# Fused linear attention and FFN on eight cores: reciprocal roots, weight splitting and turning of v rearranged

## The edit

- The reciprocal roots of the q and k norms (128x64 values per group) are no longer a `pow` on GpSimd but 12 small VectorE instructions: an integer first guess and three Newton steps, issued after the taps of steps 22 and 38.
- The low parts of the `W_out` blocks move from VectorE to GpSimd; `norm_w` is no longer multiplied into them but into y, as it is read from PSUM after transposition (ScalarE's high part and VectorE's low part, both of which read it already).
- v tiles of the heads stage are transposed into the PSUM bank of their own tile instead of one shared bank; heads 16 and 17 make no v tile, heads 20 and 21 do. The turn is issued before `apply_mix`.
- Group 1's solve takes scratch in PSUM rather than in group 0's `dec`, starts at head 0 and does 5 pieces a head (before: head 2, 6 pieces). VectorE scales y from head 12 on (before: 18).
- The positions of weight loads, z products and GpSimd's fillers are moved. With `WHOLE = 0` all output heads keep the three matmuls, and the code for `WHOLES` is inactive.

```diff
-TILE_AT = {j: j - NB for j in range(NB, NVH)}
+TILE_HEADS = (0, 1, 2, 3, 4, 5, 6, 7, 8, 9, 10, 11, 12, 13, 14, 15, 18, 19, 20, 21)
+TILE_AT = {NB + n: h for n, h in enumerate(TILE_HEADS)}
...
+NORM_OPS, ROOT_GUESS = 12, float(0x5F3759DF - (1 << 22) - (1 << 30))
+NORMS_AT = (22, 38)
...
 V_TURN = 1
-SCALE_ON_ACT = 18
+WHOLE = 0
+WHOLE_AT = -2
+SCALE_ON_ACT = 12
 TWO_Y_BANKS = 22
-Z_PAIRS = {t: (t % 4 == 0) if t < N_QK - 2 else 4 for t in range(Z_FROM, EARLY, 2)}
...
+Z_COUNTS = (1, 1, 1, 0, 1, 0, 1, 0, 0, 0, 1, 0, 1, 4, 4, 4, 4, 4, 4, 4)
+Z_MID = 0
+Z_AHEAD, V_AHEAD = 4.5, 3.5
+Z_PAIRS = {Z_FROM + 2 * n: c for n, c in enumerate(Z_COUNTS)}
...
-SOLVE_FROM, SOLVE_A_TAP, SOLVE_A_HEAD = N_QK - 2, 2, 6
-SECOND_FROM = 2
+UP_AT, UP_STEP = 19, 1.2
+SOLVE_FROM = 30
+SOLVE_A_TAP = 2
+SOLVE_A_HEAD = 5
+SECOND_FROM = 0
 W2_AT = EARLY + 20
-GATES_OUT, GATES_IN = 10, 12
-PRODUCTS_IN = 8.2
-DIFFERENCES_AT, PREPARE_AT, BETAS_AT, EXCHANGES = 16, (22, N_QK + 6), EARLY - 1, (EARLY + 1, EARLY + 18)
-DECAYS_AT = 22
+GATES_OUT, GATES_IN = 9, 11
+PRODUCTS_IN = (8.7, 7.9)
+DIFFERENCES_AT = 14
+PREPARE_AT = (22, 39)
+BETAS_AT = 43.3
+EXCHANGES = (45, 62)
+FIRST_FILL = 4500
+DECAYS_AT = 24
...
-    s += [(N_QK + 2 * p - LOOK if p < NB // 2 else EARLY + TILE_AT[2 * p] - 2.8, ("v", p)) for p in range(NVH // 2)]
-    s += [(max(Z_AFTER[NQ * g] - 4.5, Z_AFTER[NQ * (g - 1) - 1] + 0.8 if g > 1 else 0) + k / 10, ("z", g, k))
+    s += [(N_QK + 2 * p - LOOK if p < NB // 2 else EARLY + TILE_AT[2 * p] - V_AHEAD, ("v", p)) for p in range(NVH // 2)]
+    s += [(max(Z_AFTER[NQ * g] - Z_AHEAD, Z_AFTER[NQ * (g - 1) - 1] + 0.8 if g > 1 else 0) + k / 10, ("z", g, k))
...
-    s += [(EARLY + GH + 2 + i + 0.7, ("up" if i < 4 else "lin", i % 4)) for i in range(8)]
+    s += [(EARLY + UP_AT + UP_STEP * i + 0.7, ("up" if i < 4 else "lin", i % 4)) for i in range(8)]
...
-            return (low_dve, DVE_LOW.index(b) + 1) if b in DVE_LOW else (low_pool, POOL_LOW.index(b) + 1)
+            return low_pool, AT[b] + 1
...
-            tmp = (dec_t[0][:, :, :, :].rearrange("p v s t -> p (v s t)") if g else psW[1])[:, 0:NV * r * n].rearrange("p (v s t) -> p v s t", v=NV, s=r)
+            tmp = (psW[1], psT[0])[g][:, 0:NV * r * n].rearrange("p (v s t) -> p v s t", v=NV, s=r)
...
+        def v_bank(v):
+            return psT[v % 2] if v < NB else tile_banks[BANK_OF[N_QK + v]]
...
-            others += [(2 * k + PRODUCTS_IN, (k,), load_products) for k in range(NKH)]
+            others += [(2 * k + PRODUCTS_IN[k >= NKH - 2], (k,), load_products) for k in range(NKH)]
...
-            def squares(g):
-                pool.wait_ge(ld_prods[g], 16 * GK)
-                diag = prods_t[g][:, 0:(T - 1) * (RW + 1) + 1:RW + 1]
-                pool.tensor_scalar(norm_sq[:, g, 0, :], diag, 1e-24, None, ALU.max).then_inc(norms_set, 1)
-                pool.tensor_scalar(norm_sq[:, g, 1, :], prods_t[g][:, 2 * T:2 * T + (T - 1) * (RW + 1) + 1:RW + 1], 1e-24, None, ALU.max).then_inc(norms_set, 1)
-
-            def norms(g):
-
-                pool.wait_ge(norms_set, 2 * (g + 1))
-                link(pool.tensor_tensor(inv_norm[:, g], norm_sq[:, g], half[:, 0:1].unsqueeze(2).broadcast_to([P, 2, T]),
-                                        ALU.pow))
-
             def scale_q(g, h):
+                if h == 0:
+                    pool.wait_ge(norms_set, NORM_OPS * (g + 1))
+                    pool.wait_ge(ld_prods[g], 16 * GK)
...
-                return ([(2500, lambda: squares(g)), (1500, lambda: norms(g))]
-                        + [(1200, lambda h=h: scale_q(g, h)) for h in range(2)]
+                return ([(1200, lambda h=h: scale_q(g, h)) for h in range(2)]
...
-            run(prepare(0), [next_low] * 5, 3500)
+            run(prepare(0), [next_low] * 5, FIRST_FILL)
             lows_till(PREPARE_AT[1])
             pool.wait_ge(prep_set, 1)
             pool.memset(mix[1][:, :, TH:T, 0:TH], 0.0).then_inc(mix_zero, 1)
-            run(prepare(1), [next_low] * 3, 3500)
+            run(prepare(1), [low_before_heads] * 4, SECOND_FILL)
...
-                    pe.wait_ge(conv_done, BANK_BEFORE[t] + 1)
+                    if BANK_BEFORE[t] < EARLY:
+                        pe.wait_ge(conv_done, BANK_BEFORE[t] + 1)
+                    else:
+                        pe.wait_ge(v_tok, BANK_BEFORE[t] - N_QK + 1)
...
-                if not early:
-                    pe.wait_ge(v_tok, v)
-                ps = psT[v % 2] if early else psT[0]
+                ps = v_bank(v)
...
+                if h - V_TURN in TILE_OF:
+                    turn_v(TILE_OF[h - V_TURN])
                 if h < NVH:
                     apply_mix(h)
-                if h - V_TURN in TILE_OF:
-                    turn_v(TILE_OF[h - V_TURN])
...
-                act.activation(parts_of(b)[0], raw_of(b), ACT.Copy,
-                               scale=nw[:, 0:1] if b[0] == "o" else 1.0).then_inc(w_high, 1)
+                act.activation(parts_of(b)[0], raw_of(b), ACT.Copy).then_inc(w_high, 1)
...
-                act.activation(y_hi[:, h % 2, :], y_bank(h)[:, :], ACT.Copy).then_inc(y_high, 1)
+                to = y_hi[:, h % 2, :].bitcast(F32) if h < WHOLE else y_hi[:, h % 2, :]
+                act.activation(to, y_bank(h)[:, :], ACT.Copy, scale=nw[:, 0:1]).then_inc(y_high, 1)
...
+                        if g:
+                            dve.wait_ge(v_tok, NB)
+                        else:
+                            dve.wait_ge(conv_done, SCRATCH_FREE)
...
+            def norms(g):
+
+                dve.wait_ge(ld_prods[g], 16 * GK)
+                h_, y, t = norm_sq[:, :, :], inv_norm[:, g], root_tmp[:, :, :]
+                for a in range(2):
+                    first = a * 2 * T
+                    dve.tensor_scalar(norm_sq[:, a, :], prods_t[g][:, first:first + (T - 1) * (RW + 1) + 1:RW + 1], 1e-24, -0.5,
+                                      ALU.max, ALU.mult).then_inc(norms_set, 1)
+                dve.wait_ge(norms_set, NORM_OPS * g + 2)
+                dve.tensor_scalar(y.bitcast(I32), h_.bitcast(I32), -0.5, ROOT_GUESS, ALU.mult, ALU.add).then_inc(norms_set, 1)
+                for n in range(3):
+                    dve.wait_ge(norms_set, NORM_OPS * g + 3 * n + 3)
+                    dve.tensor_tensor(t, y, y, ALU.mult).then_inc(norms_set, 1)
+                    dve.wait_ge(norms_set, NORM_OPS * g + 3 * n + 4)
+                    dve.tensor_tensor(t, t, h_, ALU.mult).then_inc(norms_set, 1)
+                    dve.wait_ge(norms_set, NORM_OPS * g + 3 * n + 5)
+                    dve.scalar_tensor_tensor(y, t, 1.5, y, ALU.add, ALU.mult).then_inc(norms_set, 1)
...
-                dve.tensor_tensor(y_lo[:, h % 2, :], y_bank(h)[:, :], y_hi[:, h % 2, :].bitcast(F32), ALU.subtract).then_inc(y_low, 1)
+                dve.scalar_tensor_tensor(y_lo[:, h % 2, :], y_bank(h)[:, :], nw[:, 0:1], y_hi[:, h % 2, :].bitcast(F32), ALU.mult,
+                                         ALU.subtract).then_inc(y_low, 1)
...
+                if t in NORMS_AT:
+                    norms(NORMS_AT.index(t))
...
-                work += [lambda: lows_till(EARLY + h - 0.5)]
```

More of the change, by code:

```diff
@@ L56 @@
 WARMUP = 4
+SECOND_FILL = 2800
+FILL_LIMIT = 42
+NORM_OPS, ROOT_GUESS = 12, float(0x5F3759DF - (1 << 22) - (1 << 30))
+NORMS_AT = (22, 38)
 V_TURN = 1
-SCALE_ON_ACT = 18
+WHOLE = 0
+WHOLE_AT = -2
+SCALE_ON_ACT = 12
 TWO_Y_BANKS = 22
-Z_PAIRS = {t: (t % 4 == 0) if t < N_QK - 2 else 4 for t in range(Z_FROM, EARLY, 2)}
+Z_COUNTS = (1, 1, 1, 0, 1, 0, 1, 0, 0, 0, 1, 0, 1, 4, 4, 4, 4, 4, 4, 4)
+Z_MID = 0
+Z_AHEAD, V_AHEAD = 4.5, 3.5
+Z_PAIRS = {Z_FROM + 2 * n: c for n, c in enumerate(Z_COUNTS)}
 Z_AFTER = [t for t in sorted(Z_PAIRS) for _ in range(Z_PAIRS[t])][:NZ]
-SOLVE_FROM, SOLVE_A_TAP, SOLVE_A_HEAD = N_QK - 2, 2, 6
-SECOND_FROM = 2
-W2_AT = EARLY + 20
-GATES_OUT, GATES_IN = 10, 12
-PRODUCTS_IN = 8.2
-DIFFERENCES_AT, PREPARE_AT, BETAS_AT, EXCHANGES = 16, (22, N_QK + 6), EARLY - 1, (EARLY + 1, EARLY + 18)
-DECAYS_AT = 22
+UP_AT, UP_STEP = 19, 1.2
[3 more added lines that the diff above has]
+SECOND_FROM = 0
+W2_AT = EARLY + 20
+GATES_OUT, GATES_IN = 9, 11
[6 more added lines that the diff above has]
+DECAYS_AT = 24
 BANK_OF, BANK_BEFORE = [], []
@@ L96 @@
 STREAM = weight_stream()
+WHOLES = [("o", p) for p in range(WHOLE // 2)]
+ORDER = [b for _, b in STREAM]
+STREAM = [x for x in STREAM if x[1] not in WHOLES]
 BLOCKS = [b for _, b in STREAM]
@@ L109, in slot_of @@
     return b[1] % TSLOTS
-RINGED = [b for b in BLOCKS if b[0] in ("qk", "v", "z", "o", "cond")]
+RINGED = [b for b in ORDER if b[0] in ("qk", "v", "z", "o", "cond")]
 BEFORE = {}
@@ L117 @@
     _last[slot_of(_b)] = _b
-POOL_LOW = [b for b in BLOCKS if b[0] != "o"]
-DVE_LOW = [b for b in BLOCKS if b[0] == "o"]
 def build_program(nc, x_tok, x_feat, cond_idx, itok_ad, cond_w, w_qk, w_v, w_z, w_o, w_ab, taps, gate_col, norm_w,
@@ L170, in build_program @@
         gk = sb("gk", [P, NG, 2, NV, T])
-        norm_sq = sb("norm_sq", [P, NG, 2, T])
```

(73 more changed lines are left out.)

## The program it belongs to

```python
qkv = x @ W_qkv.T;  z = x @ W_z.T;  beta = sigmoid(x @ W_b.T)
g = -exp(A_log) * softplus(x @ W_a.T + dt_bias);  decay = exp(g)
conv = silu(four-tap causal convolution of qkv along t)      # 16 q/k heads, 32 v heads, 128 wide
q, k = l2norm(q), l2norm(k)                                  # a / max(sqrt(sum(a*a)), 1e-12)
for t in range(32):
    state = state * decay[t]
    delta = (v[t] - k[t] @ state) * beta[t]
    state = state + outer(k[t], delta)
    o[t] = q[t] @ state
y = o * silu(z)
y = y * rsqrt(mean(y * y, axis=-1) + 1e-6) * norm_w          # norm_w: one number for each of 128 columns
out = y @ W_out.T                                            # 32 heads x 128 -> 256
```

## The kernel as it stood

| what | before |
|---|---|
| median of three runs | 414.06 us |
| profiled execution, its own time | 412.76 us |
| its span, slowest core (core 5) | 411.0 us |
| spans of the eight cores | 402.9 to 411.0 us |
| granted TensorE clock, median of die 0 / die 1 | 0.941 / 0.887 |
| busy: PE / DVE / ACT / POOL | 347.7 / 291.4 / 248.6 / 187.7 us |
| chain that ended last: PE / DVE / POOL / ACT | 37% / 27% / 14% / 11% of the span |
| DVE idle ahead of the first product of the solve (L309), until POOL's `dec` (L527) | 14.3 us |

### Its profile

The page is one execution under the profiler, slowest core; times in us unless marked ns, Lnnn a source line. Parts: engine busy times, 40 slices in busy tenths (PEclk is TensorE's granted clock), DMA queues, the critical chain, the costliest instruction groups (busy, mean ns, idle before and its releaser), DMA issues.

```text
span 411.0 us, 8561 instructions; the slowest of 8 cores (402.9 to 411.0 us)
## 1 busy us (share of the span) xinstructions
PE 347.7 (85%) x3286; PEld 268.0 (65%) x3286; DVE 291.4 (71%) x457; ACT 248.6 (61%) x660; POOL 187.7 (46%) x157
## 2 busy tenths in 40 slices
PE   6796997798459979949989787779998999678996
PEld 3575775576347758737767565657776776456884
DVE  1497795665079898853599999998878789954122
ACT  2589586887134556505687666679997876432321
POOL 5552227789970445992733222323326565200232
PEclk9898998988677888868887888999999999989999
DMA  4610867756243425064111011108352332000001
GB/s 105 182 53 22 153 134 143 145 127 160 70 121 65 101 61 122 2 160 120 53 53 52 1 53 52 28 27 229 81 187 78 102 83 100 0 2 0 2 1 51
DMA packets 41016, 33.72 MB, mean 82 GB/s; under 512 B 29136, under 2 KB 30224, under 8 KB 40592
## 3 DMA queue, kind: packets, MB, share of 16 engines
q1 hardware_dynamic: 32400, 29.97, 28.7%
q10 hardware_dynamic: 8448, 3.15, 3.3%
q0 software_dynamic: 128, 0.07, 0.1%
HBM read 27.28 MB, written 5.90 MB: 81 GB/s over the span
## 4 chain that ended last, share of the span: by engine, by line
PE 37%; DVE 27%; POOL 14%; ACT 11%; issue 5%; DMA 4%; ACTq 1%; DVEq 0%; POOLq 0%
PE psW L627 9%; PE psT L627 7%; PE psP L627 6%; PE psO L627 6%; DVE conv L1041 6%; POOL inv_norm L493 5%; DVE mix L311 4%; DVE dec L309 4%; POOL wlo L455 4%; DMA raw<-in_w_qk 3%; DVE ybuf L1127 3%; DVE y_lo L1137 3%; DVE wlo L1063 2%; PE psO L708 2%; ACT conv L882 2%
## 5 line engine op out<-in xcount | busy, mean ns | idle before, releaser
L1041 DVE SCALAR_TENSOR_TENSOR conv<-psP,taps_all,conv 128x496 f32<-128x496 f32 (+1 forms) x135 | 92.5, 710 | 28.8 <-ACT conv L882 28.1
L455 POOL TENSOR_TENSOR wlo<-raw,whi 128x512 fp32r<-128x512 f32 x50 | 66.5, 1340 | 81.2 <-ACT whi L831 81.1
L543 POOL TENSOR_TENSOR rstd<-msq,half 128x4 f32<-128x4 f32 x32 | 35.0, 1094 | 87.7 <-ACT squares_of L926 87.7
L926 ACT ACTIVATE squares_of<-ybuf 128x129 f32<-128x129 f32 x128 | 38.2, 301 | 33.4 <-PE psT L722 30.2
L1041 DVE SCALAR_TENSOR_TENSOR conv<-psW,taps_all,conv 128x496 f32<-128x496 f32 (+2 forms) x57 | 37.6, 708 | 22.3 <-ACT conv L882 22.3
L627 PE MATMUL psP<-xhi,whi 128*128 128x512 f32 x94 | 41.1, 437 | 2.2 <-DVE xlo L1029 2.1
L627 PE MATMUL psP<-xhi,wlo 128*128 128x512 f32 x94 | 39.4, 420 | 0.0
L627 PE MATMUL psP<-xlo,whi 128*128 128x512 f32 x94 | 39.4, 419 | 0.0
L831 ACT ACTIVATE whi<-raw 128x512 fp32r<-128x512 f32 x50 | 30.0, 623 | 13.8 <-DMA raw<-in_w_qk 8.6
L708 PE MATMUL psO<-vtok,mixT 32*32 32x128 f32 x1024 | 36.2, 281 | 0.0
L722 PE MATMUL psT<-ident,ybuf 128*128 128x128 f32 x128 | 21.2, 291 | 17.3 <-DVE y_lo L1137 13.8
(11 more groups left out here) (145 smaller groups left out, 847.2 us busy)
## 6 DMA issues: line engine op xcount, KB each, us to landing
raw<-in_w_qk SPq DMA_DIRECT2D x16, 256.0 KB, 4.7
raw<-in_w_z SPq DMA_DIRECT2D x16, 256.0 KB, 3.9
raw<-in_w_v SPq DMA_DIRECT2D x16, 256.0 KB, 2.8
raw<-in_w_o SPq DMA_DIRECT2D x16, 256.0 KB, 3.2
prods_d<-rows ACTq DMA_DIRECT2D x16, 192.0 KB, 3.7
prods_t<-prods_d SPq DMA_DIRECT2D x16, 192.0 KB, 3.8
mix_d<-mix SPq DMA_DIRECT2D x4, 512.0 KB, 3.7
mixT<-mix_d SPq DMA_DIRECT2D x8, 256.0 KB, 5.8
```

Source lines behind the costliest of these rows:

```text
L455: pool.tensor_tensor(lo, raw_of(b), hi.bitcast(F32), ALU.subtract).then_inc(low_pool, 1)
L543: pool.tensor_tensor(rstd[:, h % 4, :], msq[:, h % 4, :], half[:, 0:NQ], ALU.pow).then_inc(rstd_ready, 1)
L926: act.activation(squares_of[:, q % 2, :], ybuf[:, h % YBUFS, q, :], ACT.Square, scale=HD ** -0.5, accum_out=msq[:, h % 4, q:q + 1]).then_i ...
L1041: dve.scalar_tensor_tensor(d, s, taps_all[:, t, TAPS - 1 - j:TAPS - j], d, ALU.mult, ALU.add).then_inc((tap_1, tap_2, conv_done)[j - 1], 1)
```

## Expected

GpSimd's pows were taken to hold up two places in the first stage, and VectorE to pace the heads' first half; 8 + 4 + 4 + 2 - 1 + 1 = 18 us off 414.1 gave 396 us, between 387 and 406.

## Measured

The kernel now needs 6.9% less time.

The changed kernel takes 385.4 us (median of 4 runs, 384.1 to 388.3). Its ratio to the kernel before is 0.931, with a 95% interval of 0.925 to 0.937. That is 28.6 us off 414.1, where 18 were forecast.

The account below looks back on a forecast made before the run.

Parts of the forecast that it names:

- I credit 8 us of the first idle time: First stage, around 85 us: GpSimd's pow leaves TensorE 11.6 us idle; removing it was credited with 8 us.
- and 4 us of the second: First stage, around 164 us: GpSimd's second pow leaves TensorE 7.5 us idle; removing it was credited with 4 us.
- twelve small instructions: First stage: VectorE, busy only 18.2 and 21.9 us in the two stretches, has room for 3 to 4 us a group.
- 4 + 2 - 1 + 1 = 6 us: Heads: low parts off VectorE give 4 early, 2 late; six more y scalings cost 1; v's own bank gives 1.
- The rival: First stage: lower TensorE clock and VectorE's wait at step 38 return 12 of 18 us, 408 us; no own chance given.

## Review

### Why the prediction was right in direction and too small in size

The main cause: the kernel's first stage had two places at which GpSimd, which executes its list in order, held up both VectorE and TensorE. The first went with the `pow` that left GpSimd. The second went with the same move only because GpSimd's list was also put in another order. With the pow alone put back into the changed kernel the first head came 17.1 us later (405.8 instead of 385.4 us in all); with the old order of that list alone put back it came 13.9 us later (397.9 us). The reciprocal roots on VectorE, GpSimd's order and an earlier loading of v's weight blocks, made together in the kernel before, give 18.3 of the 29 us by which the profiled execution shortened; the first stage as a whole gives 21.1, the heads 6.5, the FFN 1.5. (Step 32 stands here for the start of VectorE's first tap of that step, the first head for that of its gate product; both are medians of the eight cores.) The forecast was 396 us, 18 off 414; measured were 385.4 us, below the low end of 387, at a ratio of 0.931.

- *"I credit 8 us of the first idle time."* The mechanism held, the term was mis-sized: 14.2 us were won by step 32, and 11.8 with the roots alone changed. It was sized by TensorE's idle time between 85 and 122 us, 11.6 us, of which 8 were counted with no row for the cut. The wait that ended last was VectorE's: 14.3 us before the first product of the triangular solve, until GpSimd had prepared its matrices, with all taps of that step behind it. After the change this wait is 1.3 us. With the pow put back into the changed kernel it is 10.5 us and step 32 comes 10.2 us later. The row of that wait stood on the page of before.
- *"and 4 us of the second"* (idle time of TensorE, between 162 and 200 us). This is the step that failed, in mechanism as well. It took the second pow's 10.6 us on the chain to be worth something by itself. With the roots alone changed, GpSimd stood idle 10.2 us in the pow's place, since VectorE had taps and solve pieces to do before it came to the root, and TensorE waited 13.8 us for a low part behind that. The first head came only 7.3 us earlier than before, 4.5 less than step 32. Two more edits made up the ground: GpSimd does two weight blocks before it waits for the root (first head at 185.4 instead of 191.4 us), and the v blocks are loaded 3.5 rather than 2.8 steps ahead, so that the preparation doesn't stop for a high part (180.4 us). With GpSimd's order alone put back in the changed kernel, a wait of 14.1 us and 12.5 us of time returned. The forecast named the moved positions nowhere in its sum.
- *"twelve small instructions, which I estimate at 3 to 4 us a group, fit."* The second group took 2.9 us, 0.18 to 0.23 us an instruction; the first took 2.9 to 3.9 us, depending on the core, as one of its instructions took up to 1.23 us. They fit in time, but with the roots alone changed they came too late in VectorE's order at step 38.
- *The heads: 4 + 2 - 1 + 1 = 6 us.* (4 and 2 for the low parts early and late in the heads, 1 lost to VectorE's six more scalings of y, 1 for the turn of v.) 6.5 us were measured, by another division, so that the sum came near is luck. With the low parts of the output weights put back on VectorE the heads lost 3.6 us, where 6 had been counted. With v's turn and the solve's scratch put back they lost 7.1, where 1 had been counted. And nothing was won late: head 16 came 10.8 us sooner after head 0, and what follows it took 4.3 us longer than before. The two losses and what the other edits of the heads cost don't add up to 6.5 us in a simple way: VectorE scales y in six more heads, at 1.06 us each. Which of bank, order of the turn and scratch gives the 7.1 us wasn't tried apart, and so their mechanism is open.
- *The rival: TensorE is granted less clock once its gaps are filled, and VectorE waits at step 38 for the last products, 408 us.* VectorE did wait for products, 0.8 to 3.1 us by core, but at step 22 and not at step 38. For the clock the opposite came. On core 1 before, TensorE was busy 0.54 of the 4.3 us ahead of 108.3 us, and was then granted half speed, the 1.2 GHz level:

```profile
104.00:108.30 4.30, 0.54 (x3) 0.09 (x1) 0.00 (x0) 0.81 (x2) 4.14 (x3) 1.00 0.53 107
108.30:115.10 6.80, 4.52 (x11) 3.62 (x12) 0.00 (x0) 0.60 (x1) 6.72 (x5) 0.50 0.12 39
```

The Trainium skill, "TensorE: Matmul & The Clock Gate", section "HAM oscillation — how this bites in real kernels", says that idle gaps between bursts of matmuls put the array back to the low clock; the two rows agree. With fewer gaps, core 1's mean granted clock rose from 0.941 to 0.968. A higher clock buys little here: before the change all eight cores took 161.5 to 162.0 us for the heads, at clocks from 0.93 to 0.99 in that stretch. (With the low parts back on VectorE two cores had a clock of 0.88 and 0.89 there and took 160.9 and 160.5 us, where the other six took 159.0.) In the stage ahead of them four cores had a clock of 0.81 to 0.84 and four one of 0.91 to 0.93, and their first heads came at 199.0 and 198.2 us in the median.

Left open: 2.8 us of the first stage, which lie in positions that weren't tried, and how the 1.5 us of the FFN come about.

### What to carry to other kernels

Size a removed instruction by the wait that it ended on each engine, and not only by the idle time of the busiest one: VectorE's single wait of 14.3 us stood against 11.8 us won with the roots alone changed and 14.2 us with all of the change. TensorE's idle time of 11.6 us was near the first of these, and only the 8 credited of it fell short; but it doesn't show which instruction all the rest waits behind. When work moves to another engine, its consumer inherits the place that it has in that engine's list; here the second root took 2.9 us rather than 10.6 to compute, and was waited for 10.2 us instead, until the work that didn't need it was issued ahead. Where a list has a filler in the middle of a critical sequence, look at when that filler's input is ready: one that came at step 42 rather than 40 stopped the sequence for 8.6 us.

### What the runs showed of the hardware

GpSimd's `pow` took 10.56 us on 128x64 values and 1.09 us on average on 128x4: its time grows with the columns. Twelve VectorE instructions, three Newton steps among them, replace the former in 2.9 us in the changed kernel, or up to 3.9 where one of them took longer.

VectorE's product of y with its scale, with both operands in SBUF, took 924 ns in the median of 20 in the changed kernel, and up to 1773. With the 16 low parts of the output weights back on VectorE, and fewer blocks on GpSimd, the same 20 products took 683 in the median. VectorE's product of y with its gate, which reads one operand from PSUM, stayed at 680 ns in the changed kernel, 692 at most. The changed kernel's two lines, then that of the kernel with the low parts back:

```profile
L1173 DVE TENSOR_TENSOR ybuf<-psO,gate x32: 675/680/692, 179.6 to 322.8; 128x512 f32<-128x512 f32 x32
L1179 DVE TENSOR_TENSOR ybuf<-ybuf,rstd x20: 680/924/1773, 254.8 to 330.2; 128x512 f32<-128x512 f32 x20
```

```profile
L1193 DVE TENSOR_TENSOR ybuf<-ybuf,rstd x20: 676/683/1461, 262.0 to 338.4; 128x512 f32<-128x512 f32 x20
```

In the changed kernel the ten products that took 1.16 us or more all ran beside a weight product of GpSimd; the ten others took 0.68 to 0.69 us, beside nothing or beside its 128x4 `pow`.

The Trainium skill, "GPSIMD Engine Reference", section "1. Specifications", says that the two engines share SBUF interfaces and that VectorE instructions with two SBUF inputs contend with GpSimd. The rows agree. So work moved from VectorE to GpSimd is not all taken from VectorE: y's scaling took 1.06 us on average with the low parts on GpSimd and 0.85 with them on VectorE.
